# Expert products as three f32r terms with weights split on the chip

## The diff under test

Both expert products are computed as three f32r products (high by high, high by low weights, low by high weights) in place of one f32 product. For this, the weights of all experts are loaded raw and split on the chip: ScalarE writes the high part (rounded to f32r), VectorE the low part (raw minus high), 16 pieces of 128 x 1024 each. The input rows and hidden rows of each tile are split in the same way by ScalarE and VectorE. The high parts take the memory in which the residual rows of most elements lay. So the shared expert ahead of the tiles now works on elements 5, 6 and 7, whose rows are still in `xb`, and the rows of elements 0 to 4 are loaded behind the tiles, between the loads of the expert results. Element numbers in the loops go through `ORDER`. Work buffers of the tiles (`xs`, `ys`, `hid`) move into buffers of the attention stage. VectorE's order in the tile loop and in the tail changes as shown.

```diff
-LOADED = BATCH - 3
-FIRST_W2 = 4
+STORED = BATCH - EARLY
+ORDER = (5, 6, 7, 0, 1, 2, 3, 4)
+FIRST_W2 = 2
...
+        hidT_hi = [sb(f"hidT_hi{i}", [P, FC, P], F32R) for i in range(2)]
+        hidT_lo = [sb(f"hidT_lo{i}", [P, FC, P], F32R) for i in range(2)]
...
+        w1_hi = sb("w1_hi", [P, E, DCH * FF], F32R)
+        w2_hi = sb("w2_hi", [P, E, FC * D], F32R)
...
-        acc = [rows[n] if n < LOADED else xb[n % 3] for n in range(BATCH)]
+        acc = [xb[ORDER[n] % 3] if n < EARLY else rows[n - EARLY] for n in range(BATCH)]
...
-            for b in range(4):
+            load_acc(3)
+            load_results(0)
+            load_shared(4)
+            load_acc(4)
+            load_results(1)
+            load_acc(5)
+            load_results(2)
+            load_shared(5)
+            load_acc(6)
+            load_results(3)
+            load_acc(7)
+            load_results(4)
+            result(0)
+            for b in range(5, BATCH):
                 load_results(b)
-            load_shared(5)
-            for b in range(4, BATCH):
-                load_results(b)
-            for b in range(EARLY):
-                result(b)
             load_shared(6)
-            result(3)
...
+            def high(i):
+                nc.scalar.copy(piece(i, w1_hi, w2_hi), piece(i, w1_raw, w2_raw)).then_inc(split_hi, 1)
+
+            act.wait_ge(w_in2[0], 16 * (E + FIRST_W2))
+            for i in range(E + 1):
+                high(i)
             act.wait_ge(rden_in, 32 * BATCH * PAIRS)
...
-                nc.scalar.copy(xsT[:].rearrange("p c n -> p (c n)"), psX[:, 0:D]).then_inc(c_xt_sb, 1)
+                nc.scalar.copy(xsT_hi[:].rearrange("p c n -> p (c n)"), psX[:, 0:D]).then_inc(c_xt_hi, 1)
...
-                nc.scalar.activation(hidT[:].rearrange("p f n -> p (f n)"), psHT[:], ACT.Relu).then_inc(c_ht_sb, 1)
+                need(act, c_f2, j - 1)
+                nc.scalar.activation(hidT_hi[j % 2][:].rearrange("p f n -> p (f n)"), psHT[:], ACT.Relu).then_inc(c_ht_hi, 1)
...
+            def low(i):
+                dve.wait_ge(split_hi, i + 1)
+                nc.vector.tensor_tensor(piece(i, w1, w2), piece(i, w1_raw, w2_raw), piece(i, w1_hi, w2_hi).bitcast(F32),
+                                        ALU.subtract).then_inc(split_lo, 1)
+
+            for i in range(SPLIT[0]):
+                low(i)
...
-            for j in range(TILES + 2):
+            def low_in(j):
+                dve.wait_ge(c_xt_hi, j + 1)
+                nc.vector.tensor_tensor(xsT[:].rearrange("p c n -> p (c n)"), psX[:, 0:D],
+                                        xsT_hi[:].rearrange("p c n -> p (c n)").bitcast(F32), ALU.subtract).then_inc(c_xt_sb, 1)
+
+            def low_turn(j):
+                dve.wait_ge(c_ht_hi, j + 1)
+                need(dve, c_f2, j - 1)
+                nc.vector.scalar_tensor_tensor(hidT_lo[j % 2][:].rearrange("p f n -> p (f n)"), psHT[:], 0.0,
+                                               hidT_hi[j % 2][:].rearrange("p f n -> p (f n)").bitcast(F32), ALU.max,
+                                               ALU.subtract).then_inc(c_ht_sb, 1)
+
+            for j in range(TILES + 3):
+                if 0 < j <= TILES:
+                    hidden_tile(j - 1)
                 if j < TILES:
-                    hidden_tile(j)
-                if j >= 2:
-                    result_tile(j - 2)
+                    low_in(j)
+                if 2 <= j < TILES + 2:
+                    low_turn(j - 2)
+                if j >= 3:
+                    result_tile(j - 3)
 
...
             dve.wait_ge(s_step, 4 * BATCH)
+            combine(0)
             add_all(3)
-            combine(0)
             combine(1)
+            combine(2)
             add_all(4)
-            combine(2)
...
+                terms = ((xsT_hi, w1_hi), (xsT_hi, w1), (xsT, w1_hi))
                 for c in range(DCH):
-                    last = nc.tensor.matmul(psH[:], xsT[:, c, :],
-                                            w1[:, bass.ds(e, 1), c * FF:c * FF + FF].rearrange("p a f -> p (a f)"),
-                                            start=(c == 0), stop=(c == DCH - 1))
+                    for k, (x_, w_) in enumerate(terms):
+                        last = nc.tensor.matmul(psH[:], x_[:, c, :],
+                                                w_[:, bass.ds(e, 1), c * FF:c * FF + FF].rearrange("p a f -> p (a f)"),
...
+                terms = ((hidT_hi[j % 2], w2_hi), (hidT_hi[j % 2], w2), (hidT_lo[j % 2], w2_hi))
                 for f in range(FC):
-                    last = nc.tensor.matmul(psY[:, 0:D], hidT[:, f, :],
-                                            w2[:, bass.ds(e, 1), f * D:f * D + D].rearrange("p a d -> p (a d)"),
-                                            start=(f == 0), stop=(f == FC - 1))
+                    for k, (h_, w_) in enumerate(terms):
+                        last = nc.tensor.matmul(psY[:, 0:D], h_[:, f, :],
+                                                w_[:, bass.ds(e, 1), f * D:f * D + D].rearrange("p a d -> p (a d)"),
...
-            pe.wait_ge(w_in2[0], 16 * E)
-            pe.wait_ge(w_in2[1], 16 * E)
+            pe.wait_ge(split_hi, 2 * E)
+            pe.wait_ge(split_lo, 2 * E)
```

More of the change, by code:

```diff
@@ L58 @@
 EARLY = 3
-LOADED = BATCH - 3
-FIRST_W2 = 4
+STORED = BATCH - EARLY
+ORDER = (5, 6, 7, 0, 1, 2, 3, 4)
+FIRST_W2 = 2
+SPLIT = (8, 10)
 YROWS = TOKENS + P
@@ L195, in flamingo_layer @@
         sT = [sb(f"sT{i}", [P, DCH, NQ]) for i in range(2)]
-        w1 = sb("w1", [P, E, DCH * FF])
-        w2 = sb("w2", [P, E, FC * D])
+        raw_w = ctx.enter_context(ExitStack())
+        hT = raw_w.enter_context(nc.sbuf_tensor("hT", [P, FC, NQ], F32))
+        w1_raw = raw_w.enter_context(nc.sbuf_tensor("w1_raw", [P, E, DCH * FF], F32))
+        w2_raw = raw_w.enter_context(nc.sbuf_tensor("w2_raw", [P, E, FC * D], F32))
+        raw_w.close()
+        hidT_hi = [sb(f"hidT_hi{i}", [P, FC, P], F32R) for i in range(2)]
@@ L198, in flamingo_layer @@
+        hidT_lo = [sb(f"hidT_lo{i}", [P, FC, P], F32R) for i in range(2)]
+        w1 = sb("w1", [P, E, DCH * FF], F32R)
+        w2 = sb("w2", [P, E, FC * D], F32R)
         b1r = sb("b1r", [P, E, FF])
         b2r = sb("b2r", [P, E, D])
-        tgbs2 = sb("tgbs2", [P, D])
[L201 to L205, removed]
@@ L206, in flamingo_layer @@
-        hidT = sb("hidT", [P, FC, P])
-        ys = [sb(f"ys{i}", [P, D]) for i in range(XS)]
-        before = sb("before", [P, E, E])
+        late_rows = ctx.enter_context(ExitStack())
+        rows = [late_rows.enter_context(nc.sbuf_tensor(f"rows{n}", [P, TT, D], F32)) for n in range(STORED)]
+        late_rows.close()
+        w1_hi = sb("w1_hi", [P, E, DCH * FF], F32R)
+        w2_hi = sb("w2_hi", [P, E, FC * D], F32R)
+        tgbs2 = sb("tgbs2", [P, D])
+        xs = [xn2[:, i, :] for i in range(XS)]
@@ new lines, in flamingo_layer, with table @@
+        ys_all = xn2T[:].rearrange("p c n -> p (c n)")
+        ys = [ys_all[:, D * i:D * i + D] for i in range(XS)]
+        xsT_hi = sb("xsT_hi", [P, DCH, P], F32R)
+        xsT = sb("xsT", [P, DCH, P], F32R)
+        hid = sT[0][:, 0, :]
+        def table(at, size, pattern, **n):
+            return ys_all[:, at:at + size].rearrange(pattern, **n)
+        done = table(0, TILES * E, "p (t e) -> p t e", e=E)
+        begun = table(TILES * E, E * TOK_TILES, "p (e t) -> p e t", e=E)
+        before = table(TILES * E + E * TOK_TILES, E * E, "p (a e) -> p a e", e=E)
@@ L209, in flamingo_layer @@
+        prior = table(TILES * E + E * TOK_TILES + E * E, E * E, "p (a e) -> p a e", e=E)
         cnt = sb("cnt", [P, E])
-        begun = sb("begun", [P, E, TOK_TILES])
         tiles = sb("tiles", [P, E])
-        prior = sb("prior", [P, E, E])
         start = sb("start", [P, E])
         end = sb("end", [P, E])
-        done = sb("done", [P, TILES, E])
         shift = sb("shift", [P, E])
@@ L231, in flamingo_layer @@
         yg = [w_[:, 2 * b:2 * b + 2, :].rearrange("p e n -> p (e n)").rearrange(both, t=TT, c=2)
-              for w_ in (w1, w2) for b in range(TT)]
-        acc = [rows[n] if n < LOADED else xb[n % 3] for n in range(BATCH)]
+              for w_ in (w1_raw, w2_raw) for b in range(TT)]
+        acc = [xb[ORDER[n] % 3] if n < EARLY else rows[n - EARLY] for n in range(BATCH)]
         bank = [ctx.enter_context(nc.psum_tensor(f"bank{i}", [P, 512], F32)) for i in range(6)]
@@ L276, in flamingo_layer @@
         w_in2 = [sem(f"w_in2_{i}") for i in range(2)]
+        split_hi, split_lo, c_xt_hi, c_ht_hi = sem("split_hi"), sem("split_lo"), sem("c_xt_hi"), sem("c_ht_hi")
         sT_in = [sem(f"sT_in{i}") for i in range(2)]
         bias_in, acc_in, t_step, row_ok, ids_in, ids_T, tables_ok, ids_ok = (
-            sem("bias_in"), [sem(f"acc_in{i}") for i in range(LOADED)], sem("t_step"), sem("row_ok"), sem("ids_in"), sem("ids_T"),
+            sem("bias_in"), [sem(f"acc_in{i}") for i in range(BATCH)], sem("t_step"), sem("row_ok"), sem("ids_in"), sem("ids_T"),
```

(129 more changed lines are left out.)

## The computation

```python
x = x + tanh(g_xattn) * xattn(layernorm(x), ctx)
# the second half, on xf = layernorm(x): T = 4096 tokens, D = 256, FF = 512, 8 experts, top 2
scores = softmax(xf @ gate_w.T)
topk_w, topk_idx = top_k(scores, 2)
comb = scatter(topk_w / (topk_w.sum(-1) + 1e-20))
h = relu(einsum('td,efd->tef', xf, w1) + b1)
eo = einsum('tef,egf->teg', h, w2) + b2
y = einsum('te,teg->tg', comb, eo)
y = y + relu(xf @ ws1.T + bs1) @ ws2.T + bs2
x = x + tanh(g_ffn) * y
```

## Where the time went without the edit

| | us |
|---|---|
| median of 3 runs (lowest, highest) | 1520.85 (1519.89, 1524.77) |
| profiled execution: its time, its span | 1522.58, 1520.8 |
| TensorE busy, of the span | 1443.6 |
| VectorE, ScalarE, GpSimd busy | 886.0, 875.8, 993.2 |
| first expert product of the first tile starts | 1140.20 |
| last expert product starts | 1440.55 |
| busy TensorE, 1200 to 1300 us, of 100 us | 100.00 |
| busy VectorE, ScalarE, GpSimd there | 27.47, 23.63, 64.46 |
| granted TensorE clock there | 1.00 |

### Profiler output for the unedited kernel

One profiled execution on the slowest core, in us unless ns is written; L12 is line 12 of the kernel. 1 busy time (PEld: TensorE's weight loads), 2 busy tenths in 40 slices (PEclk: granted clock), 3 DMA queues, 4 the chain that ended last, 5 costly groups with the idle time before them and its releaser, 6 DMA issues. The chain is left out here.

```text
span 1520.8 us, 21308 instructions
## 1 busy us (share of the span) xinstructions
PE 1443.6 (95%) x6201; PEld 1101.9 (72%) x6201; DVE 886.0 (58%) x1427; ACT 875.8 (58%) x1629; POOL 993.2 (65%) x864
## 2 busy tenths in 40 slices
PE   4999999999999999999999999999879999999998
PEld 3787787777778777777777777777556677677655
DVE  5767667767766777776677677665232222222245
ACT  3688678668768876866877686687112222222221
POOL 4579578588868858877885886698335666444300
PEclk9999999999999999999999999999899999999999
DMA  5122113112211311311231131027631122112181
GB/s 135 29 49 77 29 42 91 43 42 78 70 28 50 97 29 42 105 43 28 63 85 30 47 85 35 25 61 250 202 95 61 64 67 65 65 63 66 42 310 67
DMA packets 56445, 112.37 MB, mean 74 GB/s; under 512 B 19844, under 2 KB 25476, under 8 KB 56080
## 3 DMA queue, kind: packets, MB, share of 16 engines
q1 hardware_dynamic: 39936, 79.34, 18.2%
q0 software_dynamic: 8992, 18.96, 3.9%
q10 hardware_dynamic: 7408, 12.72, 2.6%
HBM read 60.60 MB, written 25.08 MB: 56 GB/s over the span
## 5 line engine op out<-in xcount | busy, mean ns | idle before, releaser
L516 POOL TENSOR_TENSOR p_lo<-probs,p_hi 128x512 fp32r<-128x512 f32 x512 | 666.8, 1319 | 224.9 <-ACT p_hi L682 222.0
L680 ACT ACTIVATE probs<-bank 128x512 f32<-128x512 f32 x512 | 307.3, 600 | 154.7 <-PE bank L1398 138.9
L1009 DVE TENSOR_REDUCE mcol<-psMS 128x1 fp32r<-128x1024 f32 x256 | 313.1, 1223 | 142.3 <-PE psMS L1370 139.9
L682 ACT ACTIVATE p_hi<-bank 128x512 fp32r<-128x512 f32 x512 | 305.6, 597 | 0.0
L1397 PE MATMUL bank<-q,k 128*128 128x512 f32 x512 | 213.6, 417 | 4.7 <-DVE q L1015 4.7
L1411 PE MATMUL bank<-p_hi,v_hi 128*128 128x512 f32 x512 | 202.6, 396 | 3.5 <-POOL p_lo L516 3.5
L1413 PE MATMUL bank<-p_lo,v_hi 128*128 128x512 f32 x512 | 202.6, 396 | 0.0
L1398 PE MATMUL bank<-q,k 128*128 128x512 f32 x512 | 202.4, 395 | 0.0
L1412 PE MATMUL bank<-p_hi,v_lo 128*128 128x512 f32 x512 | 201.1, 393 | 0.0
L1370 PE MATMUL psMS<-k,q 128*128 128x512 f32 x512 | 161.9, 398 | 7.6 <-DMA q<-q 4.4
L601 POOL DMA_INDIRECT y_dram<-ys,id_i x72 | 70.6, 981 | 115.5 <-DVE ys L1258 113.0
(11 more groups left out here) (203 smaller groups left out, 2189.0 us busy)
## 6 DMA issues: line engine op xcount, KB each, us to landing
k<-k SPq DMA_DIRECT2D x64, 256.0 KB, 3.7
q<-q SPq DMA_DIRECT2D x64, 128.0 KB, 2.3
denp<-rden_dram SPq DMA_DIRECT2D x64, 128.0 KB, 2.9
w<-y_dram SPq DMA_DIRECT2D x16, 512.0 KB, 10.8
xb<-in_x SPq DMA_DIRECT2D x8, 512.0 KB, 4.4
xn_dram<-xn SPq DMA_DIRECT2D x8, 512.0 KB, 4.9
xn2T_dram<-xn2T SPq DMA_DIRECT2D x8, 512.0 KB, 3.2
sT<-xn2T_dram SPq DMA_DIRECT2D x8, 512.0 KB, 5.5
```

The source lines that it names most:

```text
L516: nc.gpsimd.tensor_tensor(p_lo[:, n % NL, :], probs[:, n % NB, :], p_hi[:, n % NP, :].bitcast(F32), ALU.subtract).then_inc(p_lo_ok, 1)
L680: nc.scalar.activation(probs[:, n % NB, :], psS[n % 2], ACT.Exp, scale=SCALE).then_inc(exp_done, 1)
L682: nc.scalar.activation(p_hi[:, n % NP, :], psS[n % 2], ACT.Exp, scale=SCALE).then_inc(p_hi_ok, 1)
L1009: nc.vector.reduce_max(mcol[:, h % 2, t:t + 1], psMS[:], AX.X).then_inc(mx_done, 1)
```

## Forecast, written ahead of the run

The prediction took the tile stage to be bound by TensorE. Its terms, 47 us saved over 72 tiles and 7 us of costs, gave 1521 - 47 + 7 = 1481 us, with a range of 1465 to 1504.

## Measured

The kernel now needs 1.8% less time.

The changed kernel takes 1494.26 us (median of 4 runs, 1491.51 to 1498.04) against 1520.44 us before (4 runs). The ratio is 0.9824, with a 95% interval of 0.9803 to 0.9845: it is faster by 26 us. The forecast was 1481 us with a range of 1465 to 1504, so the time is inside the range, 13 us above the point.

What follows compares the result with a forecast made beforehand.

Steps and rivals of the forecast that it cites:

- The prices of the f32r products: Tile stage, TensorE: first product 1.38 us, second about 1.4 to 1.5 us, period falling from 4.10 to about 3.45 us.
- VectorE stays under the period, and its results come one stage ahead of their use: Tile loop: two more VectorE operations, from 1.1 to about 2.2 us a tile, still under the period.
- The saving: Tile stage: 72 tiles at 0.65 us less each save 47 us.
- The durations on VectorE: Tile loop: VectorE operations taken at 0.69 us for 512 columns, giving about 2.2 us a tile.
- The splits ahead of the tiles cost 2 us: Ahead of the tiles: ScalarE and VectorE splits lie mostly in waits for tables and loads; 2 us charged.
- The tail costs 4 us: Behind the tiles: VectorE combines the first element before adding the first shared result; TensorE stalls some 4 us.
- filling and draining costs 1 us: Tile stage: filling and draining the longer pipeline costs 1 us.
- The mechanism of the stall: Behind the tiles: VectorE combines first (3.7 us) and waits for its load; TensorE, needing the banks read, stalls some 4 us.
- The rival, short matmuls at 0.19 us or more each: Second product: weight loads or address instructions need 0.19 us or more; period 4.3 us, time 1542 us; slower: chance 0.10.

Runs made afterwards that it cites:

- a kernel with the same tile stage: Changed kernel with VectorE's old order behind the tiles (shared results of the fourth and fifth elements added earlier): 1489.97 us, ratio 0.9811.
- the kernel with holes of 0.43 us per tile: Changed kernel without the high by low-weights term of the second product (8 matmuls per tile instead of 12): 1493.76 us, ratio 0.9832.

## Review

### Why the prediction was right in its direction and 13 us too low

**The main cause of the measured 26 us is that f32r matmuls are cheaper than f32 ones on TensorE, which bounded the tile stage.** With the matmuls alone put into the kernel before, with no splitting and no new order, it took 1475.5 us against 1519.5: 44 us. The change gets only 26 of them. VectorE then sets the period of a tile: with a second buffer for the hidden rows, which opens the loop through VectorE, the time fell by 15.8 us. And the tail grew by 5 us.

- *The prices of the f32r products* (6 x 0.23 = 1.38 us for the first, 1.4 to 1.5 for the second, where no row showed short f32r matmuls). They were right. Where TensorE is the limit, the first takes 1.39 us and the second 1.43, with 0.12 us from one 256-column matmul to the next, and the period is 3.48 us against a forecast of about 3.45; the 0.03 us are 2 us of the whole. The Trainium skill, page "TensorE: Matmul & The Clock Gate", section "Back-to-back issue gap", has 262 cycles at 2.4 GHz for the isolated gap of a matmul of 256 columns, 109 ns, and 216 ns for 512; these traces show some 10 and 15 ns more for each f32r matmul. The 131 ns that the section gives for matmuls of 512 columns in a long row is not met by the f32r matmuls here, which take 230 ns.
- *"VectorE stays under the period, and its results come one stage ahead of their use"*. This is the step that failed. The busy time was right: VectorE stays under the period (0.69 + 0.41 + 0.68 + 0.41 = 2.2 us of 3.68). The results do not come a stage ahead: the low part of an input tile is made in the same period in which TensorE wants it, and stands in program order behind the bias add, which waits until the transposes of the hidden rows before it have left the single buffer. Transposes, bias add, low part and first product thus form a loop of 3.68 us without the second product in it. The saving was 72 x 0.42 = 30 us, not 47. A second buffer for the hidden rows brought the period to 3.48 us and the time from 1494.3 to 1478.5 us; dropping 4 of the 12 matmuls of the second product left it at 1493.8 us. The profile of before had shown the wait: the bias add sat idle for 2.02 us with the transposes as its releaser, which cost nothing while TensorE was the limit.
- *The durations on VectorE* were taken from one row of 0.69 us for 512 elements. The Trainium skill, page "VectorE: DVE Perf Modes", section "The TRN2 errata — SBUF-src ops pay a fixed extra latency per instruction", gives (N + 151) / 0.96 ns for an f32 `tensor_tensor`, which is 691, 424 and 1224 ns for 512, 256 and 1024 elements (the last two an estimate by that formula). The traces agree: 0.69 us, 0.41 to 0.42 us, and 1.22 us for a low part of the weights.
- *The splits ahead of the tiles cost 2 us*. They cost nothing that the traces show: the tile stage began at 1135.77 us against 1138.99. Nor are those 3 us a gain of the change: 2.0 us of them were there at 88 us, while the first expert weight is loaded at 1032 us, and two executions with the same instructions up to the tiles differ by 2.5 us in their start. With only the weight loads moved, the kernel before took 1520.5 us against 1518.3.
- *The tail costs 4 us, since VectorE combines the first element before it adds the shared result; filling and draining costs 1 us*. Measured: 5.1 and 1.5 us. The mechanism of the stall was right: it was 3.39 us. Another 1.66 us, which the forecast had left out, went because TensorE was granted its lower clock level (0.51) for 3.5 us soon after it. With VectorE's old order the tail fell from 83.5 to 79.0 us. Of the 1.5 us it is open what the longer pipeline has, since a kernel with the same tile stage had 0.4 us less than the kernel before outside the steady period (7.8 against 8.2 us); the granted clock at the start of the stage differed between the two.
- *The rival, short matmuls at 0.19 us or more each*, which would have given 1542 us, did not occur: with the expert's address in a register they follow each other at 0.12 us.

Put together, 1521 - 30 + 1.5 + 5 - 3 = 1494 us. The error of 13 us is 14.4 us for the VectorE loop, 2 us for the products themselves and 1.6 us of tail and filling, less 5 us in the head (2 charged, 3 seen). These 5 us are in part luck, as they rest on the spread between executions; without them the error would be larger.

### What to carry to other kernels

Before a bounding engine is made faster, follow the other engines' waits around one period: a wait that costs nothing today (a single buffer that is read late) can be the next limit, and a new operation placed behind it in program order lengthens that loop even though its engine is idle nearly half of the time (1.73 of 3.68 us). A high busy share of TensorE doesn't show whether it is the limit, since matmuls count until their results land; the distance between starts does, and so does leaving out matmuls. Where VectorE frees the banks of a product, work that waits for a DMA belongs behind the freeing.

### What the runs showed of the hardware that was not expected

The hole in TensorE's work was only about 0.2 us per tile, and the granted clock stayed at 1.00 through it; even the kernel with holes of 0.43 us per tile kept 1.00 from 1200 to 1380 us, with TensorE busy for 88% of it. A single stall of 3.39 us, however, was followed by 0.9 us of work at full clock and then by 3.5 us at the lower level (0.51) while TensorE was busy. In the kernel with two buffers for the hidden rows the same stall (3.51 us) was followed by 5.9 us at 0.50, and the same 16 matmuls took 6.65 us in place of 3.72. And three f32r terms cost more than three quarters of one f32 product: the first product fell from 1.72 to 1.39 us, which is 0.81, and the second from 1.73 to 1.43, 0.83. An f32 product of 512 columns takes 0.86 us (two instructions of 0.43), a quarter of it is 0.215, and one f32r matmul of the same shape takes 0.23.
